# A shorter ladder of tables at the start of a token-and-tower kernel, with the weight split moved in front of it

## The diff under test

Power 192 is made from power 64 by the formula for a cube (four operations for six); the rounds that double `XY` treat its X and Y halves together where an operand is shared (four, four and five operations for six each). The load of qkv's weights goes ahead of the loads of B, one load of `inv_ar` moves to ScalarE's queue, and ScalarE makes `qkvh` and `minus` before the squarings. TensorE's split no longer waits for the powers and uses bank 1 in place of bank 0. The bias `fc1_b` is added later by GpSimd, not by eight matmuls on TensorE. ScalarE copies `routraw` and `leafraw` out of PSUM ahead of its first chunk. VectorE sums chunk 0's products before it begins on chunk 1, and ScalarE's order around chunks 7 to 9 differs. Of the diff two one-line hunks (the allocation of `b1add`, and the removal of qkv's load from its old place) and most context are left out.

```diff
@@ -49,7 +49,7 @@
 DVE_POWERS = DVE_Z + 3 + 2 * (LOGS - 2)
-DVE_U = DVE_POWERS + 6 * 4
+DVE_U = DVE_POWERS + 4 + 4 + 4 + 5
 DVE_W1 = DVE_U + 3
...
@@ -338,8 +339,8 @@
             sp.dma_start(ldt[:, :], logdt.unsqueeze(0).to_broadcast([P, H])).then_inc(ld_exp, 16)
-            for rows in halves:
-                sp.dma_start(iar[rows, :], inv_ar).then_inc(ld_exp, 16)
+            sp.dma_start(iar[halves[0], :], inv_ar).then_inc(ld_exp, 16)
+            sp.dma_start(qkvraw[:, :, :], qkvT.rearrange("(k p) o -> p k o", p=P)).then_inc(ld_qkv, 16)
             for r, rows in enumerate(halves):
@@ -541,7 +541,10 @@
                 scales(n - FIRST + 3)
-            for s in range(CHUNKS - FIRST + 2, STEPS):
+            scales(CHUNKS - FIRST + 2)
+            pool.wait_ge(b1copied, 1)
+            link(pool.tensor_tensor(fc1bias[:, :], b1raw[:, :], b1add[:, :], ALU.add))
+            for s in range(CHUNKS - FIRST + 3, STEPS):
                 scales(s)
@@ -624,6 +627,7 @@
         def _(act):
+            act.dma_start(iar[N:P, :], inv_ar).then_inc(ld_exp, 16)
             for r in range(2):
@@ -637,6 +641,10 @@
             act.activation(Y[:, :, 0], btab[:, 1, :], ACT.Copy, scale=-2.0).then_inc(b_out, 1)
+            act.wait_ge(ld_const, 16 * 6)
+            act.activation(minus[:, :], ident, ACT.Copy, scale=-1.0).then_inc(minus_set, 1)
+            act.wait_ge(ld_qkv, 16)
+            act.activation(qkvh[:, :, :], qkvraw[:, :, :], ACT.Copy).then_inc(act_set, 1)
             act.wait_ge(dve_set, DVE_Z)
@@ -647,27 +655,31 @@
                 act.activation(PS[:, 0, 0:H], power(j)[0], ACT.Square).then_inc(act_tab, 1)
+            act.wait_ge(act_tab, 5 + 2 * (LOGS - 2))
+            act.activation(base[:, 9, :], base[:, 10, :], ACT.Copy, scale=3.0).then_inc(act_tab, 1)
             act.wait_ge(dve_set, DVE_POWERS)
-            for j in range(3):
-                act.activation(bank((6, 7, 1)[j]), pwb[:, j, :, :].rearrange("p x h -> p (x h)"),
+            for j in range(2):
+                act.activation(bank((6, 7)[j]), pwb[:, j, :, :].rearrange("p x h -> p (x h)"),
                                ACT.Copy).then_inc(pw_out, 1)
             for e, j in ((0, 0), (1, 1), (3, 2)):
                 for x, t in enumerate((Er, Ei)):
                     act.activation(t[:, :, e], pw[:, j, x, :], ACT.Copy).then_inc(e_out, 1)
             for d in range(ND - 1):
                 if d == 2:
-                    act.wait_ge(dve_set, DVE_POWERS + 6)
+                    act.wait_ge(dve_set, DVE_POWERS + 4)
                 act.activation(U[:, 1, d, :], ui[:, d, :], ACT.Copy, scale=sgn[:, 0:1]).then_inc(u_out, 1)
-            act.wait_ge(ld_qkv, 16)
-            act.wait_ge(ld_const, 16 * 6)
-            act.activation(minus[:, :], ident, ACT.Copy, scale=-1.0).then_inc(minus_set, 1)
-            act.activation(qkvh[:, :, :], qkvraw[:, :, :], ACT.Copy).then_inc(act_set, 1)
             for c in range(3):
                 act.wait_ge(lowmm, c + 1)
                 act.activation(qkvl[:, :, :].rearrange("p k x -> p (k x)")[:, c * 512:(c + 1) * 512],
-                               bank((4, 5, 0)[c]), ACT.Copy).then_inc(qkvld, 1)
+                               bank((4, 5, 1)[c]), ACT.Copy).then_inc(qkvld, 1)
+            act.wait_ge(qkvld, 3)
+            act.activation(bank(1), pwb[:, 2, :, :].rearrange("p x h -> p (x h)"), ACT.Copy).then_inc(pw_out, 1)
+            act.wait_ge(pe_set, 1)
+            act.activation(routraw[:, :, :].rearrange("p k x -> p (k x)"), bank(6), ACT.Copy).then_inc(gated, 1)
+            act.wait_ge(pe_set, 2)
+            act.activation(leafraw[:, :, :].rearrange("p k x -> p (k x)"), bank(5), ACT.Copy).then_inc(staged, 1)
@@ -772,22 +784,21 @@
-            act.wait_ge(pe_set, 1)
-            act.activation(routraw[:, :, :].rearrange("p k x -> p (k x)"), bank(6), ACT.Copy).then_inc(gated, 1)
             opened(0, 0)
-            act.wait_ge(pe_set, 2)
-            act.activation(leafraw[:, :, :].rearrange("p k x -> p (k x)"), bank(5), ACT.Copy).then_inc(staged, 1)
             act.wait_ge(gated, 1)
             opened(0, 1)
             act.wait_ge(pe_set, 3)
-            act.activation(fc1bias[:, :], PS[:, 0, 0:JH], ACT.Copy).then_inc(b1copied, 1)
+            act.activation(b1add[:, :], PS[:, 0, 0:JH], ACT.Copy).then_inc(b1copied, 1)
             paired_tables(1, 0)
             with act.Fori(0, 3) as it:
                 for par in range(2):
                     next_opened(it, par)
-            next_opened(3, 0)
+            paired_tables(4, 1)
+            closed(3, 0)
+            paired_operands(4, 0)
+            m_unshifted(4, 0)
+            closed(3, 1)
             paired_operands(4, 1)
-            closed(3, 1)
             m_unshifted(4, 1)
@@ -920,6 +931,7 @@
             act.wait_ge(mdone, 2)
+            act.wait_ge(pool_set, POOL_TABLES + 7)
             turn(1, True, True, False)
@@ -1068,25 +1080,34 @@
-            t = PS[:, 2, 0:H]
-            for to, op, first, second in ((U[:, 0, 2, :], ALU.subtract, 0, 1), (ui[:, 2, :], ALU.add, 1, 0)):
-                (ar, ai), (br, bi) = power(6), power(7)
-                tt(t, ai, (br, bi)[second], ALU.mult)
-                tt(to, ar, (br, bi)[first], ALU.mult)
-                tt(to, to, t, op)
+            ur, ui1, ur2 = U[:, 0, 0, :], ui[:, 0, :], PS[:, 0, 0:H]
+            link(dve.scalar_tensor_tensor(PS[:, 3, 0:H], ur2, 4.0, base[:, 10, :], ALU.mult, ALU.subtract))
+            dve.wait_ge(act_tab, 7 + 2 * (LOGS - 2))
+            link(dve.scalar_tensor_tensor(PS[:, 2, 0:H], ur2, 4.0, base[:, 9, :], ALU.mult, ALU.subtract))
+            tt(ui[:, 2, :], PS[:, 3, 0:H], ui1, ALU.mult)
+            tt(U[:, 0, 2, :], PS[:, 2, 0:H], ur, ALU.mult)
             dve.wait_ge(b_out, 2)
             for j, m in ((0, 1), (1, 2), (2, 4)):
                 dve.wait_ge(pw_out, j + 1)
-                wr, wi = (PS[:, (6, 7, 1)[j], x * H:(x + 1) * H].unsqueeze(2).to_broadcast([P, H, m])
-                          for x in range(2))
-                t = PS[:, 2:4, :].rearrange("p b x -> p (b x)")[:, 0:H * m].rearrange("p (h m) -> p h m", m=m)
+                wr, wi = (PS[:, (6, 7, 1)[j], x * H:(x + 1) * H] for x in range(2))
+                wr = wr.unsqueeze(2).unsqueeze(3).to_broadcast([P, H, 2, m])
+                wi = wi.unsqueeze(2).to_broadcast([P, H, m])
+                t = PS[:, 2:4, :].rearrange("p b x -> p (b x)")
                 x, y, x_, y_ = X[:, :, 0:m], Y[:, :, 0:m], X[:, :, m:2 * m], Y[:, :, m:2 * m]
-                tt(t, y, wi, ALU.mult)
-                tt(x_, x, wr, ALU.mult)
-                tt(x_, x_, t, ALU.add)
-                tt(t, x, wi, ALU.mult)
-                tt(y_, y, wr, ALU.mult)
-                tt(y_, y_, t, ALU.subtract)
+                xy, xy_ = XY[:, :, :, 0:m], XY[:, :, :, m:2 * m]
+                if m < 4:
+                    t = t[:, 0:2 * H * m].rearrange("p (h x m) -> p h x m", x=2, m=m)
+                    tt(t, xy, wr, ALU.mult)
+                    tt(x_, y, wi, ALU.mult)
+                    link(dve.scalar_tensor_tensor(y_, x, -1.0, wi, ALU.mult, ALU.mult))
+                    tt(xy_, xy_, t, ALU.add)
+                else:
+                    t = t.rearrange("p (h m) -> p h m", m=m)
+                    tt(xy_, xy, wr, ALU.mult)
+                    tt(t, y, wi, ALU.mult)
+                    tt(x_, x_, t, ALU.add)
+                    tt(t, x, wi, ALU.mult)
+                    tt(y_, y_, t, ALU.subtract)
             assert count[0] == DVE_U, count[0]
@@ -1149,7 +1170,9 @@
             dve.wait_ge(qkvld, 3)
-            overlapped(0, 0)
+            product_sums(0, 0)
+            first_product(1, 1)
+            second_product(1, 1)
             overlapped(1, 1)
@@ -1668,19 +1691,18 @@
-            pe.wait_ge(dve_set, DVE_POWERS)
             pe.wait_ge(minus_set, 1)
             pe.wait_ge(act_set, 1)
             for c in range(3):
                 x = slice(c * 512, (c + 1) * 512)
-                pe.matmul(bank((4, 5, 0)[c]), ident, qkvraw[:, :, :].rearrange("p k x -> p (k x)")[:, x],
+                pe.matmul(bank((4, 5, 1)[c]), ident, qkvraw[:, :, :].rearrange("p k x -> p (k x)")[:, x],
                           start=True, stop=False)
-                pe.matmul(bank((4, 5, 0)[c]), minus[:, :], qkvh[:, :, :].rearrange("p k x -> p (k x)")[:, x],
+                pe.matmul(bank((4, 5, 1)[c]), minus[:, :], qkvh[:, :, :].rearrange("p k x -> p (k x)")[:, x],
                           start=False, stop=True).then_inc(lowmm, 1)
             pe.wait_ge(ld_w1, 16 * 5)
             pe.wait_ge(pool_set, 1)
             pe.wait_ge(ld_const, 16 * 6)
-            pe.wait_ge(dve_set, DVE_POWERS + 12)
+            pe.wait_ge(dve_set, DVE_POWERS + 8)
             for o in range(KD):
@@ -1694,10 +1716,9 @@
             for j in range(JH):
-                pe.matmul(PS[:, 0, j:j + 1], ident, b1raw[:, j:j + 1], start=True, stop=False)
                 for k in range(KD):
```

(4 more changed lines are left out.)

## The program it belongs to

```python
dt = exp(log_dt);  A = -exp(inv_A_real) + 1j * A_imag
dtA = A * dt[:, None]
dA = (1.0 + dtA / 2) / (1.0 - dtA / 2)
V = exp(log(dA)[:, :, None] * arange(L))            # powers dA^0 .. dA^255
K = 2.0 * einsum('chn,hnl->chl', C * B, V).real      # c over the 16 images
# then: attention and tree, which use qkv_w, fc1_w, fc1_b, norm2_b, Wq @ routers, leaf_values @ Wout
```

## Where the time went without the edit

| what | before |
| --- | --- |
| time, median of 3 runs (lowest to highest) | 502.08 us (501.42 to 502.32) |
| the profiled execution: its time, its span | 502.32 us, 500.5 us |
| TensorE busy over the span | 442.5 us (88%) |
| VectorE, ScalarE, GpSimd busy over the span | 353.1, 293.3, 193.0 us |
| seven squarings done (VectorE, L1068) | 18.77 us |
| last operation on `XY` done (VectorE, L1033) | 38.45 us |
| first matmul of qkv's split; last matmul of fc1's bias ends | 26.17 us; 43.31 us |
| ScalarE's `fc1bias` copy ends | 43.53 us |
| GpSimd busy between 20.0 and 38.5 us; between 58 and 72 us | 17.43 of 18.50 us; 14.00 of 14.00 us |
| granted TensorE clock, 20 to 38.5, 38.5 to 43, 43 to 58 us | 1.00, 0.51, 0.81 |
| `fc1raw` load: issued; time to landing | 20.55 us; 7.3 us |
| `b1raw`, the last of the small constants: issued; time to landing | 7.53 us; 1.6 us |

### One profiled run, no edit

The page is one execution under the profiler, slowest core; times in us unless marked ns, Lnnn a source line. Parts: engine busy times, 40 slices in busy tenths (PEclk is TensorE's granted clock), DMA queues, the critical chain, the costliest instruction groups (busy, mean ns, idle before and its releaser), DMA issues.

```text
span 500.5 us, 11532 instructions
## 1 busy us (share of the span) xinstructions
PE 442.5 (88%) x3897; PEld 404.0 (81%) x3897; DVE 353.1 (71%) x837; ACT 293.3 (59%) x612; POOL 193.0 (39%) x185
## 2 busy tenths in 40 slices
PE   0099668899999999999999999999999999998993
PEld 0069667787888898988988988988988988988992
DVE  5999987997877785546486486486486486485685
ACT  3824654788876777467357357356356356356641
POOL 0495997642442110516306306306306306305102
PEclk9995999999999999999999999999999999999999
DMA  4541768444442211001002002002002001001002
GB/s 127 171 144 44 174 176 232 114 108 127 127 117 85 64 43 38 27 2 42 1 2 84 0 0 84 0 0 84 0 0 84 0 0 42 0 0 43 3 1 85
DMA packets 39904, 30.96 MB, mean 62 GB/s; under 512 B 19520, under 2 KB 35264, under 8 KB 39872
## 3 DMA queue, kind: packets, MB, share of 16 engines
q1 hardware_dynamic: 29024, 27.55, 18.4%
q10 hardware_dynamic: 10848, 3.02, 2.7%
HBM read 17.97 MB, written 12.58 MB: 61 GB/s over the span
## 4 chain that ended last, share of the span: by engine, by line
PE 67%; DVE 14%; issue 6%; POOL 5%; ACT 3%; DMA 2%; SPq 1%; POOLq 1%; DVEq 0%; ACTq 0%
PE PS L332 18%; PE PS L334 17%; PE PS L333 17%; PE PS L1625 5%; PE PS L1752 3%; PE PS L1667 3%; DVE XY L1033 2%; POOL Wb L511 2%; PE PS L1598 2%; DVE lTl L1317 1%; DVE outb L1377 1%; POOL Wa L511 1%; DMA craw<-in_c_ri 1%; DVE PS L1033 1%; PE PS L1634 1%
## 5 line engine op out<-in xcount | busy, mean ns | idle before, releaser
L1346 DVE TENSOR_TENSOR gl<-PS,gh 128x512 fp32r<-128x512 f32 x56 | 38.7, 691 | 62.1 <-ACT gh L851 34.5
L848 ACT ACTIVATE PS<-PS,fc1bias 128x512 f32<-128x512 f32 x56 | 36.7, 655 | 75.3 <-PE PS L334 74.4
L332 PE MATMUL PS<-fc2h,gh 128*128 128x256 f32 x256 | 73.6, 287 | 2.9 <-DVE gl L1346 1.5
L561 POOL TENSOR_SCALAR pst<-mv 128x4 f32<-128x4 f32 x15 | 4.2, 280 | 185.4 <-DVE pst L1330 185.4
L334 PE MATMUL PS<-fc2l,gh 128*128 128x256 f32 x256 | 71.5, 279 | 0.0
L333 PE MATMUL PS<-fc2h,gl 128*128 128x256 f32 x256 | 71.4, 279 | 0.0
L332 PE MATMUL PS<-x2Th,fc1h 128*128 (+2 forms) x144 | 54.5, 379 | 0.0
L332 PEld LDWEIGHTS PS<-fc2h,gh 128*128 128x128 f32 x256 | 48.0, 188 | 6.8 <-DVE pst L1330 1.6
L333 PE MATMUL PS<-x2Th,fc1l 128*128 (+2 forms) x144 | 53.0, 368 | 0.0
L334 PE MATMUL PS<-x2Tl,fc1h 128*128 (+2 forms) x144 | 52.9, 367 | 0.0
L333 PEld LDWEIGHTS PS<-fc2h,gl 128*128 128x128 f32 x256 | 48.2, 188 | 1.0
(11 more groups left out here) (254 smaller groups left out, 1442.7 us busy)
## 6 DMA issues: line engine op xcount, KB each, us to landing
h<-h_scratch SPq DMA_DIRECT2D x16, 256.0 KB, 3.7
q_scratch<-qe SPq DMA_DIRECT2D x16, 256.0 KB, 2.3
qf<-q_scratch SPq DMA_DIRECT2D x16, 256.0 KB, 2.9
out_tokens<-outb SPq DMA_DIRECT2D x14, 256.0 KB, 2.3
h_scratch<-tokev ACTq DMA_DIRECT2D x10, 256.0 KB, 2.9
craw<-in_c_ri SPq DMA_DIRECT2D x16, 128.0 KB, 2.6
craw<-in_c_ri SPq DMA_DIRECT2D x32, 64.0 KB, 2.4
h_scratch<-tokev SPq DMA_DIRECT2D x6, 256.0 KB, 2.8
```

The lines of the kernel that those rows point to most:

```text
L332: pe.matmul(dst, ah, bh, start=start, stop=False, **kw)
L848: act.activation(bank(j % 2), bank(j % 2), ACT.Gelu, bias=fc1bias[:, j:j + 1]).then_inc(gact, 1)
L1346: dve.tensor_tensor(gl[:, j % 2, :], bank(j % 2), gh[:, j % 2, :].bitcast(F32), ALU.subtract).then_inc(gldone, 1)
```

## Expected

VectorE was taken to bound the start, then GpSimd, later TensorE. Savings of about 2, 1.4, 1.0 and 0.5 us move chunk 0's sum 4.9 us; GpSimd's limit leaves 4.4 us: 497.7 us, range 496.5 to 499.8.

## Timing with the edit

About level: a run takes 0.45% less time than it did.

| what | before | after |
| --- | --- | --- |
| time, median (lowest to highest), us | 502.08 (501.42 to 502.34, 5 runs) | 500.04 (498.91 to 500.28, 5 runs) |
| span of the profiled execution, us | 500.5 | 498.2 |
| squarings done (VectorE), us | 18.77 | 20.80 |
| chunk 0's sum starts, us | 42.55 | 40.39 |
| GpSimd goes on with chunk 2, us | 48.17 | 45.71 |

The ratio after to before is 0.9955 (95% interval 0.9943 to 0.9966), so the kernel is 1.7 to 2.9 us faster. The forecast was 4.4 us.

What follows compares the result with a forecast made beforehand.

Steps and rivals of the forecast that it cites:

- the large load as the danger: ScalarE before the squarings: waiting for constants and the 0.77 MB load could delay them 6 us, giving 503.4 us; slower given 0.03.
- The path that was priced: ScalarE before the squarings: constants landing at 9.1 us plus 1.8 us of work make 10.9 against 11.07; 0.2 us at most.
- VectorE's tables: power 192: VectorE's tables: four operations of about 0.46 us, 1.85 us together, replace six taking 3.90 us, saving about 2 us.
- The rounds that double the table: VectorE's tables: rounds of 3.87, 4.35 and 7.5 us fall to about 3.0, 3.9 and 7.4 us, saving 1.4 us.
- The order of sums and copies: Before chunk 0's sum: skipping chunk 1's first product saves 1.0 us, and ScalarE's copying XY first saves 0.5 us.
- TensorE's staging: TensorE after fc1raw lands at 27.9 us: weight products 3.5 us, bias 4 to 7 us, ending by 38.5 us.
- GpSimd as the next limit: GpSimd's restart: its tables, ending at 43.45 us, become the limit; restart at 43.2 to 44.2 us instead of 48.17.
- Start gains carry to the end: After GpSimd's restart: an earlier start carries to the end; 4 to 5 us, less a little at hand-overs, leaves 4.4 us.

## Afterwards

### Why the prediction was wrong

**The main cause: the 768 KB load of qkv's weights was moved in front of the small ones, and it made `aim` (the imaginary part of A) late.** The kernel gained 2.04 us where 4.4 were forecast. The forecast said that GpSimd "gains only what the squarings do, 0 to 0.4 us", so that the squarings would end at the old time or a little sooner. They ended 2.03 us later, because VectorE waited 1.75 us for `aim`. With qkv's load put back behind the small loads, ScalarE's `qkvh` and `minus` behind the squarings, and all else of the change kept, the kernel took 497.44 us, 4.65 us under the kernel before; the kernel before with only the new order of loads took 503.8 us, 1.7 us more, with the same 1.75 us wait for `aim`. The new tables and the new order won 4.19 us up to chunk 0's sum, and about half of that was lost again in the first 8 us.

**The step that failed.** The forecast did name the large load as the danger, but priced it only on the path where it was read: B and the small constants, needed by ScalarE at 7 to 9 us. It left out the load on the other queue, `aim`, which VectorE reads at 6.15 us and which in the kernel before landed at about 4.6 us. In the kernel after it was issued 0.6 us later and took 6.1 us instead of 3.3. The issue order alone cost 0.2 us at most: with `aim` still issued at 1.34 and 1.97 us but no large load beside it, it landed by 5.7 us, VectorE did not wait, and the squarings ended at 18.96 us against 18.77.

The path that was priced came out too small as well, hidden behind `aim`. The forecast counted from constants landing at 9.1 us, the time of the kernel before, had no term for B, and said that ScalarE would be held 0.2 us at most. In the kernel after the last of the constants landed at 10.3 us (issued at 7.44, 2.9 us). With `inv_ar`'s second load back on SyncE's queue, where the kernel took 498.82 us, `aim` was in time, but B landed 5.2 us after its issue, at 10.04 us, and ScalarE reached the squarings at 12.82 us where the kernel before has them at 11.07; they ended at 20.50 us, 1.7 us late. In the kernel before B's loads took 2.4 us.

**VectorE's tables: power 192 right, the rounds gained less.** Power 192 was put at 1.85 us and took 22.69 - 20.84 = 1.85. The rounds that double the table were put at 3.0, 3.9 and 7.4 us and took 3.57, 3.96 and 7.3, so that they gave 0.9 us and not 1.4. The first was 0.6 us longer: its two operations of 512 elements, in which runs of one element of the table stand 8 apart, took 1.1 us each and not the 0.71 taken from the width. With the old operations put back the kernel took 2.7 us more.

**The order of sums and copies: right in kind, a little too large.** Put at 1.5 us, it gave 0.5 us at ScalarE's copy and 0.78 us at the sum. In all the stretch from the squarings to the sum shrank by 4.19 us, not the 4.9 of the forecast.

**TensorE's staging: in time, by the wrong sum.** It was to end by 38.5 us and ended at 38.75 us. It waited for `fc1raw` until 28.10 us after 10.3 us of idling, and the granted clock was then 0.50 until 32 us. The two weight products took 6.2 us and not 3.5 (the first 3.78 us, against 1.89 before); the bias took 4.4 us, within the 4 to 7 allowed for it. The staging was still 2.9 us ahead of chunk 0.

**GpSimd as the next limit: close, but chunk 0 still came last.** The forecast had chunk 0 multiplied at 42.2 us, about 1 us before GpSimd's tables would end. With qkv's load put back the tables ended at 43.26 us, chunk 0 at 43.55 us, and GpSimd, released by TensorE, went on at 43.91. In the kernel after the same three times are 45.07, 45.35 and 45.71 us. Where GpSimd goes from its tables to such a product without a wait, 0.20 us pass between them, so chunk 0 held it by some 0.4 us in both. Two things made chunk 0 late against the forecast. The sum before it began at 38.71 and not 37.7 us. And from the start of the sum to the end of chunk 0 the forecast left 4.5 us, where the kernel before had taken 5.26 (42.55 to 47.81 us) and this one took 4.84. That the restart at 43.91 us lies inside the forecast's 43.2 to 44.2 us is in part luck: the two limits happened to lie within 0.3 us of each other.

**Start gains carry to the end: right up to 478 us, then luck.** 2.46 us were won at GpSimd's restart and 2.46 us at 478 us. After that the profiled execution lost 1.35 us in the last stage, where TensorE ran at half its clock, and got 1.2 us back in the final stores (last section), and the medians differ by 2.04 us.

### What to carry to other kernels

In this kernel the reader of the large load was served in time and the loss came elsewhere. A transfer moved forward has to be priced against every load in flight in the same microseconds, on all queues, above all against those whose reader waits on landing with no slack. List for each early load the landing time and the time of its first reader; where the slack is a microsecond or two, a large load belongs behind it. When a gain comes out at half of what the rows promise, look first at whether the stretch ahead of the change has kept its length.

### What the runs showed that was not expected

TensorE's clock at the very end. After TensorE's idle time in the tree of the last group (busy 0.35 of 2 us between 486 and 488 us in the kernel after) the last stage ran at a granted clock of 0.50, where the kernel before kept 1.00, though TensorE was nearly as idle there in the same stretch of the code (busy 0.42 of 2 us between 488.4 and 490.4 us). The windows of the kernel after (us, busy times of PE, PEld, DVE, ACT, POOL, granted clock, DMA share, GB/s), then of the kernel before:

```profile
486.00:488.00 2.00, 0.35 (x4) 0.12 (x2) 1.77 (x9) 0.60 (x1) 0.00 (x0) 0.88 0.00 0
488.00:490.00 2.00, 1.79 (x8) 1.82 (x9) 1.83 (x8) 0.00 (x0) 0.00 (x0) 0.50 0.00 0
490.00:492.00 2.00, 1.97 (x10) 1.56 (x8) 1.23 (x3) 0.36 (x1) 0.62 (x1) 0.50 0.00 0
```

```profile
488.00:490.00 2.00, 0.66 (x4) 0.42 (x4) 1.73 (x12) 0.60 (x1) 0.00 (x0) 1.00 0.00 0
490.00:492.00 2.00, 1.32 (x11) 1.35 (x12) 1.86 (x6) 0.00 (x0) 0.00 (x0) 1.00 0.00 0
```

The last operations of VectorE waited for TensorE in the kernel after; in the kernel before they waited 0.49 us for GpSimd:

```profile
495.06 0.99 DVE L1573 TENSOR_TENSOR x<-PS,o 128x256 f32<-128x256 f32 x2 [1.52 <-PE PS L335]
```

The last VectorE operation ended at 496.05 instead of 497.16 us, 1.11 us sooner, where 2.46 us had been won at 478 us; the final stores then took 2.2 us to the end of the span instead of 3.3, and so the span is 2.3 us shorter after all. The code of that stage is the same in all the kernels. From the last group of transposes to the last VectorE operation the profiled executions took 20.31 us in the kernel after and 20.33 with `inv_ar`'s second load put back, both at a clock of 0.50 from 488 us to the end; the kernel before, the one with only its loads reordered, and the two with qkv's load put back took 18.96 to 19.02 us, with the clock low for part of the stage or not at all. So 1.3 us of the profiled difference between the kernel after and the one with qkv's load put back (498.2 against 495.1 us) go with this clock, and only 1.8 us are the start. The single times of the kernel after point the same way: 498.91 us at a mean granted clock of 0.979, 499.71 to 500.28 us at 0.965 to 0.974. What decides on the clock there, and whether the moved load has a part in it, no run here tells.
